# Layer normalisation applied by ScalarE in a fused attention and feed-forward kernel, with all engine orders rearranged

## What was changed

For all macros but the first, `normalise1` and `normalise2` move from VectorE to ScalarE, as `rstd * x + (-mean * rstd)`. ScalarE's `normalise1` writes the tile twice, as `work` and rounded as `xn_hi`, in place of `xn_high`. `var_1` and `var_2` gain a tiny negation, `rstd_1` and `rstd_2` a tiny product. Macro 0 is still normalised on VectorE. The order of calls is changed on TensorE, VectorE, ScalarE and GpSimd, in the start stage and in the loop.

```diff
 # ScalarE
             def var_1(a, b):
...
+                nc.scalar.activation(minus_mean1[:, J * b:J * b + J], mv1[:, J * b:J * b + J, 0], ACT.Copy, scale=-1.0)
                 nc.scalar.activation(var1[:, J * b:J * b + J], mv1[:, J * b:J * b + J, 1], ACT.Copy, bias=D * LN_EPS,
                                      scale=float(D)).then_inc(ln1_var, 1)
...
+            def normalise1(a, b, j):
+                q = a * 2 + b
+                rt = J * b + j
+                act.wait_ge(shift1_done, q + 1)
+                act.wait_ge(exp_lo_done, q * G)
+                nc.scalar.activation(work[:, j, :], x_sb[b][:, j, :], ACT.Identity, bias=shift1[:, rt:rt + 1],
+                                     scale=rstd1[:, rt:rt + 1])
+                act.wait_ge(scores_done, q * G)
+                nc.scalar.activation(xn_hi[:, j, :], x_sb[b][:, j, :], ACT.Identity, bias=shift1[:, rt:rt + 1],
+                                     scale=rstd1[:, rt:rt + 1]).then_inc(xn_hi_done, 1)
+
+            def normalise2(a, b, j):
+                rt = J * b + j
+                act.wait_ge(shift2_done, a * 2 + b + 1)
+                nc.scalar.activation(unmixed(ctx_sb[b][:, j, :]), mixed(x2_new[:, rt, :]), ACT.Identity,
+                                     bias=shift2[:, rt:rt + 1], scale=rstd2[:, rt:rt + 1]).then_inc(xn2_done, 1)
...
 # GpSimd
             def rstd_1(a, b):
...
+                pool.wait_ge(rstd1_done, q + 1)
+                nc.gpsimd.tensor_tensor(shift1[:, J * b:J * b + J], minus_mean1[:, J * b:J * b + J],
+                                        rstd1[:, J * b:J * b + J], ALU.mult).then_inc(shift1_done, 1)
...
 # start stage, VectorE
+            mix_orders()
             ln1(0, 0)
             normalise1(0, 0, 0)
-            mix_orders()
             normalise1(0, 0, 1)
-            ln1(0, 1)
             down_scales()
             decode(0)
+            decode(1)
             maximum(0, 0, 0)
-            decode(1)
+            decode(2)
+            maximum(0, 0, 1)
+            maximum(0, 0, 2)
             gate_up_scales()
-            maximum(0, 0, 1)
-            decode(2)
-            maximum(0, 0, 2)
+            ln1(0, 1)
             maximum(0, 0, 3)
...
 # start stage, TensorE
             scores(0, 0, 2)
-            turn_weights(0)
             scores(0, 0, 3)
             turn_ctx(0, 0, 0)
             turn_ctx(0, 0, 1)
-            turn_weights(1)
+            turn_weights(0)
             mix(0, 0, 0, 0)
...
+            turn_weights(1)
+            scores(0, 1, 0)
+            turn_weights(2)
+            scores(0, 1, 1)
+            turn_weights(3)
             mix(0, 0, 1, 0)
...
 # start stage, GpSimd
             exp_low(0, 0, 1)
-            diagonals(0)
+            exp_low(0, 0, 2)
+            ctx_low(0, 1, 0)
+            exp_low(0, 0, 3)
             rstd_1(0, 1)
-            exp_low(0, 0, 2)
-            exp_low(0, 0, 3)
             xn_low(0, 1, 0)
             xn_low(0, 1, 1)
-            ctx_low(0, 1, 0)
             ctx_low(0, 1, 1)
+            diagonals(0)
             diagonals(1)
...
 # loop, an example of the new order (VectorE; as many moves on the other engines)
+                if attend:
+                    ln1(m + 1, 1)
                 scale_odd(m, 0, 7)
-                silu(m, 0)
                 scale_odd(m, 1, 1)
-                if attend:
-                    normalise1(m + 1, 0, 0)
                 scale_odd(m, 1, 3)
+                silu(m, 0)
                 scale_odd(m, 1, 5)
-                if attend:
-                    normalise1(m + 1, 0, 1)
                 scale_odd(m, 1, 7)
```

More of the change, by code:

```diff
@@ L111, in xattn_ffn_kernel @@
         rstd2 = sb("rstd2", [P, RT], F32)
+        minus_mean1 = sb("minus_mean1", [P, RT], F32)
+        minus_mean2 = sb("minus_mean2", [P, RT], F32)
+        shift1 = sb("shift1", [P, RT], F32)
+        shift2 = sb("shift2", [P, RT], F32)
         neg_max = sb("neg_max", [P, G], F32)
@@ L490, in ffn @@
                 group_sum(m, 0, 0)
-                if not first:
-                    down(m - 1, 9, 0)
                 group_sum(m, 0, 1)
@@ L496, in ffn @@
                 if not first:
-                    down(m - 1, 9, 1)
+                    down(m - 1, 9, 0)
                 group_sum(m, 0, 4)
                 if not first:
-                    down(m - 1, 9, 2)
+                    down(m - 1, 9, 1)
                 group_sum(m, 0, 5)
                 group_sum(m, 0, 6)
+                if not first:
+                    down(m - 1, 9, 2)
                 group_sum(m, 0, 7)
+                group_sum(m, 1, 0)
                 if not first:
                     down(m - 1, 9, 3)
-                group_sum(m, 1, 0)
                 group_sum(m, 1, 1)
                 group_sum(m, 1, 2)
+                group_sum(m, 1, 3)
                 if not first:
                     down(m - 1, 10, 0)
-                group_sum(m, 1, 3)
                 group_sum(m, 1, 4)
-                group_sum(m, 1, 5)
                 if not first:
                     down(m - 1, 10, 1)
+                group_sum(m, 1, 5)
                 group_sum(m, 1, 6)
+                if not first:
+                    down(m - 1, 10, 2)
+                    down(m - 1, 10, 3)
                 group_sum(m, 1, 7)
                 group_sum(m, 2, 0)
-                if not first:
-                    down(m - 1, 10, 2)
+                if attend:
+                    scores(m + 1, 0, 0)
                 group_sum(m, 2, 1)
-                if not first:
-                    down(m - 1, 10, 3)
                 group_sum(m, 2, 2)
@@ L526, in ffn @@
                 group_sum(m, 2, 4)
-                if attend:
-                    scores(m + 1, 0, 0)
                 group_sum(m, 2, 5)
                 group_sum(m, 2, 6)
-                group_sum(m, 2, 7)
-                group_sum(m, 3, 0)
                 if attend:
                     scores(m + 1, 0, 1)
+                group_sum(m, 2, 7)
+                down(m, 0, 0)
+                down(m, 0, 1)
+                group_sum(m, 3, 0)
                 group_sum(m, 3, 1)
-                down(m, 0, 0)
@@ L549, in ffn @@
+                group_sum(m, 3, 6)
                 down(m, 1, 0)
+                down(m, 1, 1)
                 group_sum(m, 3, 7)
+                if attend:
+                    turn_ctx(m + 1, 0, 0)
+                down(m, 1, 2)
                 group_sum(m, 4, 0)
                 group_sum(m, 4, 1)
+                group_sum(m, 4, 2)
+                down(m, 1, 3)
+                group_sum(m, 4, 3)
                 if attend:
-                    turn_ctx(m + 1, 0, 0)
-                down(m, 1, 1)
@@ L583, in ffn @@
                     mix(m + 1, 0, 1, 0)
+                    mix(m + 1, 0, 1, 1)
                 group_sum(m, 5, 6)
                 down(m, 3, 0)
+                group_sum(m, 5, 7)
+                down(m, 3, 1)
+                group_sum(m, 6, 0)
+                group_sum(m, 6, 1)
                 if attend:
-                    mix(m + 1, 0, 1, 1)
                     mix(m + 1, 0, 1, 2)
-                    mix(m + 1, 0, 1, 3)
-                down(m, 3, 1)
-                group_sum(m, 5, 7)
@@ L592, in ffn @@
[L592 to L595, removed]
+                down(m, 3, 2)
+                group_sum(m, 6, 2)
+                group_sum(m, 6, 3)
+                group_sum(m, 6, 4)
+                if attend:
+                    mix(m + 1, 0, 1, 3)
+                down(m, 3, 3)
+                group_sum(m, 6, 5)
                 if attend:
                     scores(m + 1, 1, 0)
-                down(m, 3, 3)
@@ L599, in ffn @@
-                group_sum(m, 6, 3)
-                group_sum(m, 6, 4)
-                group_sum(m, 6, 5)
+                group_sum(m, 6, 6)
+                group_sum(m, 6, 7)
+                down(m, 4, 0)
+                group_sum(m, 7, 0)
                 if attend:
                     scores(m + 1, 1, 1)
-                down(m, 4, 0)
-                group_sum(m, 6, 6)
+                group_sum(m, 7, 1)
                 down(m, 4, 1)
-                group_sum(m, 6, 7)
-                group_sum(m, 7, 0)
+                group_sum(m, 7, 2)
@@ L622, in ffn @@
+                group_sum(m, 8, 0)
+                group_sum(m, 8, 1)
+                group_sum(m, 8, 2)
                 if attend:
                     scores(m + 1, 1, 3)
-                group_sum(m, 8, 0)
+                down(m, 5, 1)
+                group_sum(m, 8, 3)
+                group_sum(m, 8, 4)
                 down(m, 5, 2)
[L626 to L630, removed]
@@ L653, in ffn @@
                     mix(m + 1, 1, 0, 2)
+                group_sum(m, 9, 6)
                 group_sum(m, 9, 7)
@@ L912, in ffn @@
                 scale_odd(m, 0, 5)
+                if attend:
+                    ln1(m + 1, 1)
                 scale_odd(m, 0, 7)
+                scale_odd(m, 1, 1)
+                scale_odd(m, 1, 3)
                 silu(m, 0)
```

(192 more changed lines are left out.)

138 lines of the change are left out of this document (53 added, 85 removed).

## The program it belongs to

```python
def layernorm(x): return (x - mean(x)) / sqrt(var(x) + 1e-5)

def attention(q, k, v):                       # per batch: q, k, v are 256 x 512
    attn = softmax(einsum('bsd,bse->bde', q, k) / sqrt(512), axis=1)
    return einsum('bde,bse->bsd', attn, v)

def ffn(x):                                   # weights: 4-bit codes times fp16 scales per group of 128
    gate, up = split(x @ w_gu.T)              # 512 -> 2 x 1408
    y = (silu(gate) * up) @ w_down.T          # 1408 -> 512
    return y / sqrt(mean(y * y) + 1e-6)

x = x + attention(layernorm(x), ctx, ctx)     # x, ctx: 16 x 256 x 512, float32
x = x + ffn(layernorm(x))
```

## Baseline

| | before |
|---|---|
| median of 3 runs | 833.08 us (832.94 to 834.15) |
| profiled execution, its own time | 833.08 us |
| its span | 831.3 us |
| TensorE (PE) busy | 799.5 us, 96% |
| VectorE (DVE) busy | 615.1 us, 74% |
| GpSimd (POOL) busy | 575.5 us, 69% |
| ScalarE (ACT) busy | 528.4 us, 64% |
| mean granted TensorE clock | 0.995 |
| one normalised tile on VectorE: L747, L795 (32 each) | 651 ns, 661 ns |
| the copy to its high part on ScalarE: L1106 (32) | 629 ns |

### One profiled run, no edit

One profiled execution on the slowest core, in us unless ns is written; L12 is line 12 of the kernel. 1 busy time (PEld: TensorE's weight loads), 2 busy tenths in 40 slices (PEclk: granted clock), 3 DMA queues, 4 the chain that ended last, 5 costly groups with the idle time before them and its releaser, 6 DMA issues.

```text
span 831.3 us, 11549 instructions
## 1 busy us (share of the span) xinstructions
PE 799.5 (96%) x3625; PEld 640.7 (77%) x3625; DVE 615.1 (74%) x1017; ACT 528.4 (64%) x1010; POOL 575.5 (69%) x456
## 2 busy tenths in 40 slices
PE   3869999999999999999999999999999999999997
PEld 2555888878888788887888788887888878887885
DVE  5488757887668867788677876688677886777764
ACT  3867756576565866577574875758664775646563
POOL 4856786487766876678764877669765786655665
PEclk9999999999999999999999999999999999999999
DMA  5012000202002110012001020021100220000201
GB/s 155 2 51 101 2 26 1 76 2 102 26 1 77 52 66 11 22 56 101 27 1 54 24 102 26 0 76 52 52 26 5 72 102 1 0 2 1 101 1 51
DMA packets 17670, 35.41 MB, mean 43 GB/s; under 512 B 3774, under 2 KB 4297, under 8 KB 16585
## 3 DMA queue, kind: packets, MB, share of 16 engines
q1 hardware_dynamic: 17609, 34.67, 11.5%
HBM read 17.89 MB, written 8.39 MB: 32 GB/s over the span
## 4 chain that ended last, share of the span: by engine, by line
PE 89%; DVE 4%; POOL 2%; ACT 2%; issue 2%; DMA 1%; POOLq 0%; SPq 0%; DVEq 0%; ACTq 0%
PE psG L431 18%; PE psG L432 18%; PE psD L347 9%; PE psD L349 9%; PE psD L348 9%; PE psA L347 6%; PE psA L349 6%; PE psA L348 6%; PE psG L413 2%; PE psA L385 1%; POOL xn_lo L1400 1%; DVE part_a L811 1%; DVE work L747 1%; PE psG L347 1%; PE psG L349 1%
## 5 line engine op out<-in xcount | busy, mean ns | idle before, releaser
L1423 POOL TENSOR_TENSOR gate_up<-part_a,part_b 128x512 f32<-128x512 f32 x176 | 248.7, 1413 | 170.6 <-DVE part_b L811 135.5
L431 PE MATMUL psG<-xT_hi,gateupT 128*128 128x512 f32 x704 | 280.7, 399 | 2.9 <-DVE part_a L811 0.8
L432 PE MATMUL psG<-xT_lo,gateupT 128*128 128x512 f32 x704 | 277.3, 394 | 0.0
L811 DVE SCALAR_TENSOR_TENSOR part_b<-psG,gu_scale,part_b 128x512 f32<-128x512 f32 x176 | 131.4, 747 | 77.7 <-ACT part_b L1171 68.2
L1171 ACT ACTIVATE part_a<-psG,gu_scale 128x512 f32<-128x512 f32 x176 | 120.5, 684 | 85.6 <-PE psG L432 74.9
L431 PEld LDWEIGHTS psG<-xT_hi,gateupT 128*128 128x128 f32 x704 | 132.2, 188 | 44.0 <-DVE part_a L811 9.0
L1171 ACT ACTIVATE part_b<-psG,gu_scale 128x512 f32<-128x512 f32 x176 | 119.9, 681 | 63.4 <-PE psG L432 63.2
L811 DVE SCALAR_TENSOR_TENSOR part_a<-psG,gu_scale,part_a 128x512 f32<-128x512 f32 x176 | 131.4, 747 | 33.2 <-ACT part_a L1171 18.1
L432 PEld LDWEIGHTS psG<-xT_lo,gateupT 128*128 128x128 f32 x704 | 132.3, 188 | 28.2
L1428 POOL TENSOR_TENSOR h_lo<-h,h_hi 128x512 fp32r<-128x512 f32 x88 | 114.1, 1296 | 39.6 <-ACT h_hi L1183 39.6
L347 PE MATMUL psD<-down_hi,h_hi 128*128 128x512 f32 x352 | 140.4, 399 | 0.6 <-POOL h_lo L1428 0.5
(11 more groups left out here) (103 smaller groups left out, 1120.0 us busy)
## 6 DMA issues: line engine op xcount, KB each, us to landing
x_sb<-in_x_dram SPq DMA_DIRECT2D x16, 512.0 KB, 3.3
ctx_sb<-in_ctx_dram SPq DMA_DIRECT2D x16, 512.0 KB, 4.1
x_cur<-x_new SPq DMA_DIRECT2D x8, 1024.0 KB, 4.5
out_dram<-x_cur SPq DMA_DIRECT2D x7, 1024.0 KB, 4.2
out_dram<-x_cur SPq DMA_DIRECT2D x4, 256.0 KB, 2.0
gu_words<-_ffn_gate_up_packed_dram SPq DMA_DIRECT2D x1, 704.0 KB, 7.7
dn_words<-n_L_ffn_down_packed_dram SPq DMA_DIRECT2D x1, 352.0 KB, 5.1
gu_scale_rows<-_ffn_gate_up_scales_dram SPq DMA_DIRECT2D x1, 22.0 KB
```

What stands on the lines that cost most here:

```text
L431: nc.tensor.matmul(sum_bank(m, t, n)[:, :], w, xT_hi[:, g, :], start=True, stop=False)
L432: nc.tensor.matmul(sum_bank(m, t, n)[:, :], w, xT_lo[:, g, :], start=False, stop=True).then_inc(group_sums, 1)
L811: nc.vector.scalar_tensor_tensor(out=part, in0=sum_bank(m, t, n)[:, :], scalar=gu_scale[:, g, k, t:t + 1], in1=part, op0=ALU.mult, op1=ALU ...
L1423: nc.gpsimd.tensor_tensor(gate_up[:, k, :], part_a[:, k, :], part_b[:, k, :], ALU.add).then_inc(gate_up_done, 1)
```

## Measured

Change in run time: +1.4%.

The changed kernel took 844.9 us (844.55 to 846.03, four runs) against 833.01 us before; the ratio is 1.0143 (95% interval 1.0125 to 1.016). It is 11.9 us slower, above the range of the prediction.

A forecast was written before the change was run, and what follows sets the result against it. The prediction took TensorE to bound the kernel from the second macro on. It summed 833.1 + 4 (late scores) - 3 (made good) + 0.5 (loop) to about 834.6 us, and predicted 834.8 us, range 830.0 to 839.5.

The forecast's parts named there:

- The direction, slower: Whole kernel: slower than before by over 0.2%, given a chance of 0.45.
- the first step: Start: VectorE waits for the scales until about 9.9 us, statistics begin 6 us later, scores 4 us later.
- +1 us for the start: Start, up to the first group sums: scores 4 us late, about 3 us of it made good.
- +0.5 us for the loop: Loop over the macros: the moved normalisation and new order together add 0.5 us in all.
- VectorE would stand still for the scales: Start: with the scale copy first, VectorE idles until about 9.9 us; statistics begin at about 10.2 us.
- the scores begin 4 us late: Start: the first scores begin 4 us later than the 13.19 us of the kernel before.
- Of these 4 us I expect about 3 to be made good up to the first group sums: Start: moving back GpSimd's diagonal products and turning weights after the scores regains about 3 us.
- a worse order: Loop: a worse order of calls could cost some tenths of a us in each of eight macros.
- the move itself lies beside a full TensorE: Loop: normalisation moved to ScalarE runs while TensorE is full, so the loop can win well under 1 us.

## Afterwards

### Why the prediction was wrong

The prediction was 834.8 us and the kernel took 844.9 us. The direction, slower, was right, and so was the first step. The sum had +1 us for the start, where 7.05 us were lost, and +0.5 us for the loop, where with the end 4.8 us were lost.

- **The main cause is the new order of calls, in the start and in the loop.** With the old order put back in the start alone the kernel took 839.0 us: the start's order costs 5.9 us, and the move has no part in it, since macro 0 (the first 512 rows) is normalised on VectorE in both kernels. The other 5 us or so lie in the loop, whose macro of 512 rows lasts 98.10 us against 97.30 us before. With the normalisation put back on VectorE, all other calls in the new orders, the macro lasted 98.21 us and the kernel took 845.2 us, no less than the changed kernel, and TensorE's weight loads waited for the same evictions: the new order costs this much without the move.
- **That VectorE would stand still for the scales, and the scores begin 4 us late: right.** VectorE waited for 7.08 us, and the first scores began at 16.80 us against 13.19 us, 3.6 us late.
- **"Of these 4 us I expect about 3 to be made good up to the first group sums": this step failed.** At the first group sums, the first matmuls of the feed-forward part, nothing was left of the gain: they began 7.05 us late. Half-way it had come as forecast: with the diagonals and other calls of GpSimd moved, the scores of the second half began at 39.32 us against 39.20 us before. But the sum put the rest of the start at nothing. From there to the second half's mix (the last attention product of the start) the new order took 16.6 us in place of 12.6, so the mix began at 55.90 us against 51.77 us. Nor was the wait for the scales hidden: with their copy alone put back behind the first normalised tile the kernel took 840.5 us, 4.4 us less, and that mix began at 52.83 us, 3.1 us sooner. Which calls make the second half 4.0 us longer was not found; moving four products and two exponentials ahead gave back 0.4 us of it.
- **A cost that the prediction did not have: the clock.** In the 4.9 us ahead of that mix TensorE was busy for 2.33 us, and from 56 to 61.5 us the granted clock stood at 0.50, the 1.2 GHz level: the mix took 8.4 us in place of 5.6. Its matmuls of 512 columns started every 0.43 us. The Trainium skill (TensorE: Matmul & The Clock Gate, section "Wait — 56ns, not 53.3ns?") gives 426.7 ns from start to start at 512 columns and 1.2 GHz; the trace agrees. With the four products and two exponentials moved ahead, the mix stayed at the full clock and took 5.6 us, and the kernel 842.7 us.
- **The loop at +0.5 us was mis-sized: it and the end cost 4.8 us in the profiled executions.** The prediction read a TensorE that is idle for 0.14 us of 95 as one that can hardly lose, and gave a worse order some tenths of a us a macro in words but 0.5 us in all in the sum. It is 0.8 us in each macro of the steady loop: the waits of TensorE's weight loads, most of them for the evictions that free the banks of the group sums, grew from 0.9 to 2.1 us in one macro. The Trainium skill (Perfetto Trace Analysis, section "Identifying the Most-Contended Engine") says that TensorE's matmul busy share is no good measure of how near its limit it is, since matmuls are pipelined. The trace agrees: the busy share of a macro was over 99.8% before and after, while the macro became 0.8 us longer. The busy share of the weight loads did fall, from 81.2 to 80.1%.
- **That the move itself lies beside a full TensorE: right only with orders that make room for it.** Put into the kernel before without the new orders, it made the kernel take 855.4 us, 21.6 us more than before: TensorE's weight loads waited for evictions and for the last normalised tiles, 4.5 us in one macro. So the move and the new order cannot be priced one by one: the new loop order undoes most of the loss that the move brings to the old one, and the same order without the move is no faster. Whether another order with the move would reach 97.3 us was not tried.

What stays open: the sum of the start's parts. With the scales put back and the products moved ahead together the kernel took 840.2 us, in the median no better than with the scales alone. There the clock stayed at 0.50 from 62.5 to 68.5 us, over the first group sums, where in the kernel before it was up again after 65 us; and the executions with the scales alone differ by up to 2.8 us among themselves. And which call of the new loop order costs most was not isolated.

### What to carry to other kernels

In a start where the engines wait for each other in turn, put no call that waits for a late transfer at the head of an engine's list: moving one such call back made the first scores 2.9 us earlier, and the work some 40 us later still 3.1 us earlier. Agreement of two traces at one time in mid-start is not proof that a delay was made good; the rest of the order may have been ahead, and what follows may be longer. And when TensorE looks full, judge a new order by the start-to-start steps of its matmuls or by what holds its weight loads, not by its idle time.

### What the runs showed of the hardware

- The clock's fall depends on more than the wait just before it. It fell within a wait of TensorE of 1.97 us in the changed kernel, but not within one of 2.31 us with the products moved ahead, nor within one of 1.22 us in the kernel before. Up to the end of these waits TensorE had been busy for 2.33 of 4.90, 2.14 of 4.40 and 2.43 of 5.00 us. Executions of one kernel differ too: with the copy of the scales put back they took 839.2 us at a mean granted clock of 0.996 and 842.1 us at 0.992.
- Integer operations of VectorE took longer beside GpSimd: the first two over 128x512 in the changed kernel took 1.37 and 1.48 us while GpSimd ran two subtractions from 13.90 to 16.75 us, and the next of their kind 0.41 us.
- The transfer of 22 KB of scales, behind three of 512 to 704 KB, took its queue 5.33 us to issue before and 3.96 us in the changed kernel, against 0.4 to 0.5 us for each 512 KB load. Whether its own form or the loads ahead of it held it is not shown.
